# Exponentials one batch ahead and the combine one behind, a tanh gate, and staged convolution input

## What was changed

In body i the logits and exponentials are now those of batch i+2, the dispatch that of i+1, hidden layer and projection those of i, and the combine that of i-1. E_ch and E_cl become the two halves of one tile E_cp, both made by GpSimd and turned by one DMA transpose a batch. The combine's row sum comes from a column of ones in proch in place of the activations' accumulator. xTh is copied by ScalarE, all of slots_n by VectorE. The gate is made from tanh(z/2) in place of exp, add, reciprocal and multiply, with the factor 0.5 put into the output weights. In the convolution VectorE first copies each group of u into a contiguous buffer, which the matmuls read. The PSUM banks are dealt out anew, and xn, xTh and xTl have one buffer. The diff, cut to its core (of new function bodies only the added lines are shown):

```diff
-            return (bankH[:, 0, :], bankH[:, 1, :], bankM[:, 0, :], bankH[:, 0, :])[k]
+            return (bankA[:, :], bankS[:, 0, :], bankS[:, 1, :], bankP[:, :])[k]
...
+        def staged(g):
+            r = g % STAGES
+            return E_cp[:, r // 2, r % 2, :, :].rearrange("p t (c s n) -> p (t c) s n", s=2, n=2 * NB)
...
+            def transpose_weights(base, n):
+                if base + n > 1:
+                    sp.wait_ge(out_ps, base + n - 1)
+                sp.wait_ge(Ecl_s, base + n + 1)
+                sp.dma_start_transpose(E_cT[:, n % 2, :, :, :, :].rearrange("p a t s n -> p (a t s) n"),
+                                       E_cp[:, n % 2, :, :, :].rearrange("p a t s -> p (a t s)")).then_inc(EcT_s[n % 2], 16)
...
             def xn_parts(base, i, par, has):
-                if has(2):
-                    pool.wait_ge(xn_s, i + (base + 3))
+                nxt = 1 - par
+                if has(2):
+                    pool.wait_ge(Ec_s[TT - 1], i + (base + 3))
                     if has(0):
-                        pool.wait_ge(slots_ps, i + (base + 1))
-                    pool.tensor_tensor(xnh[:, par, :, 0:D], xn[:, par, :, :],
+                        pool.wait_ge(EcT_s[par], turned(base, i, par))
+                if has(3):
+                    pool.wait_ge(xn_s, i + (base + 4))
+                    if has(1):
+                        pool.wait_ge(slots_ps, i + (base + 2))
+                    pool.tensor_tensor(xnh[:, nxt, :, 0:D], xn[:, :, :],
                                        zero[:, :].unsqueeze(2).to_broadcast([P, TT, D]), ALU.add).then_inc(xnh_s, 1)
-                    pool.wait_ge(xnh_s, i + (base + 3))
-                    pool.tensor_tensor(xnl[:, par, :, :], xn[:, par, :, :], xnh[:, par, :, 0:D], ALU.subtract)\
+                    pool.wait_ge(xnh_s, i + (base + 4))
+                    pool.tensor_tensor(xnl[:, nxt, :, :], xn[:, :, :], xnh[:, nxt, :, 0:D], ALU.subtract)\
                         .then_inc(xnp_s, 1)
+            def combine_parts(base, i, par, has):
+                if has(2):
+                    pool.tensor_copy(E_cp[:, par, 0, :, :], E_c[:, :, :]).then_inc(Ech_s, 1)
+                    pool.wait_ge(Ech_s, i + (base + 3))
+                    pool.tensor_tensor(E_cp[:, par, 1, :, :], E_c[:, :, :], E_cp[:, par, 0, :, :], ALU.subtract)\
+                        .then_inc(Ecl_s, 1)
+            def mixer_tokens(i, nxt, has):
+                pool.wait_ge(mvar_s, 2 * i)
+                pool.tensor_tensor(mix_scale[:, nxt, :], mix_var[:, 0, nxt, :], mhalf[:, 0:TT],
+                                   ALU.pow).then_inc(mscale_s, 1)
+                pool.wait_ge(mscale_s, i)
+                if has(-2):
+                    pool.wait_ge(mT_ps, i - 1)
+                centred(xc[:, :, :], i - 1, xc_s, i)
+                pool.tensor_tensor(xm[:, :, :], xc[:, :, :], mix_scale[:, nxt, :].unsqueeze(2).to_broadcast([P, TT, D]),
+                                   ALU.mult).then_inc(xm_s, 1)
+                pool.tensor_tensor(rstd[:, bass.ds((i - 1) * TT, TT)], mix_var[:, 1, nxt, :], mhalf[:, 0:TT],
+                                   ALU.pow).then_inc(rstd_s, 1)
...
             def body1(i, par, has):
+                ffn_scale(0, i, par, has)
+                if i_is(i, -3):
+                    decay()
                 if i_is(i, 0):
                     pool.wait_ge(n2_s, 1)
                     pool.tensor_tensor(nrm[:, :], n2[:, :], mhalf[:, 0:1], ALU.pow).then_inc(nrm_s, 1)
+                xn_parts(0, i, par, has)
                 if i_is(i, -2):
                     pool.wait_ge(b2_s, 1)
                     pool.tensor_tensor(rb[:, :], b2[:, :], mhalf[:, 0:1], ALU.pow).then_inc(rb_s, 1)
+                    w1_parts()
+                combine_parts(0, i, par, has)
+                if has(-1):
+                    mixer_tokens(i, 1 - par, has)
...
+            def exps_and_copies(base, i, has):
+                if has(2):
+                    if has(1):
+                        act.wait_ge(slots_ps, i + (base + 2))
                     for t in range(TT):
+                        act.wait_ge(Ld_ps[t], i + (base + 3))
                         e = act.activation(E_dh[:, t, :], bankL[:, t, :], ACT.Exp)
                     e.then_inc(Edh_s, 1)
                 if has(1):
+                    act.wait_ge(sT_ps, i + (base + 2))
+                    act.activation(sTh[:, :], bankS[:, 0, :], ACT.Copy).then_inc(sTh_s, 1)
+                if has(2):
+                    if has(1):
+                        act.wait_ge(Edl_s, i + (base + 2))
                     for t in range(TT):
                         act.activation(E_d[:, t, :], bankL[:, t, :], ACT.Exp).then_inc(Ed_s[t], 1)
+                if has(3):
+                    act.wait_ge(xT_ps, i + (base + 4))
+                    act.activation(xTh[:, :], bankT[:, base // NB, 0:SEQ], ACT.Copy).then_inc(xTh_s, 1)
+            def projected(base, i):
+                act.wait_ge(proc_ps, i + (base + 1))
+                act.activation(proch[:, :, 0:D], bankP[:, :].rearrange("p (s d) -> p s d", d=D), ACT.Copy)\
+                   .then_inc(proch_s, 1)
             def body1(i, par, has):
                 if has(0):
+                    gelu(0, i, range(HT))
                 if has(-2):
                     act.wait_ge(mT_ps, i - 1)
+                    act.activation(mT[:, :], bankT[:, 0, :], ACT.Copy).then_inc(mT_s, 1)
+                if has(2):
+                    combine_weights(0, i, has)
+                exps_and_copies(0, i, has)
                 if has(-2):
+                    uz = bankT[:, 1, :].rearrange("p (h r c) -> p h r c", h=2, r=2)
                     act.wait_ge(uz_ps, i - 1)
                     act.activation(u_part(0, i - 2), uz[:, :, 0, :], ACT.Copy).then_inc(uh_s, 1)
                     if has(-3):
+                        act.wait_ge(z_s, i - 2)
+                    act.activation(sig[:, :, :], uz[:, :, 1, :], ACT.Tanh, scale=0.5).then_inc(tanh_s, 1)
+                if has(0):
+                    projected(0, i)
...
+            def mixer_inputs(i):
+                uz = bankT[:, 1, :].rearrange("p (h r c) -> p h r c", h=2, r=2)
+                dve.wait_ge(uh_s, i - 2)
+                dve.wait_ge(tanh_s, i - 2)
+                dve.tensor_tensor(u_part(1, i - 3), uz[:, :, 0, :], u_part(0, i - 3), ALU.subtract).then_inc(u_s, 1)
+                dve.scalar_tensor_tensor(out=z[:, :, bass.ds(i - 3, 1), :].rearrange("p h o c -> p h (o c)"),
+                                         in0=sig[:, :, :], scalar=1.0, in1=uz[:, :, 1, :],
+                                         op0=ALU.add, op1=ALU.mult).then_inc(z_s, 1)
+            def update_x(base, i):
+                dve.wait_ge(out_ps, i + base)
+                dve.reciprocal(rrow[:, :], out_bank[:, :, D]).then_inc(rrow_s, 1)
+                dve.wait_ge(rrow_s, i + base)
+                dve.tensor_scalar(hrrow[:, :], rrow[:, :], cscale[:, 0:1], None, ALU.mult).then_inc(hrrow_s, 1)
+                dve.wait_ge(hrrow_s, i + base)
+                for t in range(TT):
+                    n = (i - 1) * TT + t
+                    e = dve.scalar_tensor_tensor(out=tile(n), in0=out_bank[:, t, 0:D].unsqueeze(1),
+                                                 scalar=hrrow[:, t:t + 1], in1=tile(n), op0=ALU.mult, op1=ALU.add)
+                e.then_inc(x_s, 1)
...
+                side = not first and has(3)
+                if has(-1):
+                    dve.wait_ge(proch_s, i + base)
+                    dve.tensor_tensor(procl[:, :, :], bankP[:, :].rearrange("p (s d) -> p s d", d=D),
+                                      proch[:, :, 0:D], ALU.subtract).then_inc(proc_s, 1)
                 if first and i_is(i, 0):
                     in_rows()
                 if first and i_is(i, 2):
                     bias_parts()
+                if first and has(-3):
+                    mixer_inputs(i)
...
+                if side:
+                    dve.wait_ge(resb_s, i + 4)
+                    dve.wait_ge(o_ps, i + 4)
+                    dve.tensor_tensor(upd[:, :, :], bankT[:, 1, 0:SEQ].rearrange("p (h d) -> p h d", h=2),
+                                      resb[:, :, :], ALU.add).then_inc(upd_s, 1)
+                    dve.wait_ge(upd_s, i + 4)
+                    dve.tensor_scalar(updc[:, :, :], upd[:, :, :], CLIP, -CLIP, ALU.min, ALU.max).then_inc(updc_s, 1)
+                    dve.wait_ge(updc_s, i + 4)
+                    dve.tensor_tensor(tile((i + 3) * TT, TT), tile((i + 3) * TT, TT), updc[:, :, :], ALU.add)\
+                       .then_inc(mixed, 1)
+                    dve.wait_ge(mixed, i + 4)
+                if first and i_is(i, -3):
+                    slots_scale()
+                if has(2):
+                    dve.wait_ge(L_ps, i + (base + 3))
+                    dve.reduce_max(rowmax[:, :], bankL[:, :, :], AX).then_inc(rmax_s, 1)
+                    dve.wait_ge(rmax_s, i + (base + 3))
```

(199 more changed lines are left out.)

606 lines of the change are left out of this document (167 added, 439 removed).

## The program it belongs to

```python
def ffn(x, gamma_x, gamma_slot, slot_embeds, w1, w2):     # x layer-normed by the caller
    xn, se = rms_norm(x, gamma_x), rms_norm(slot_embeds, gamma_slot)
    logits = jnp.einsum('bsd,etd->bset', xn, se)
    dispatch = jax.nn.softmax(logits, axis=1)
    slots = jnp.einsum('bsd,bset->betd', xn, dispatch)
    h = jax.nn.gelu(slots @ w1, approximate=False)
    processed = h @ w2
    combine = jax.nn.softmax(logits.reshape(b, s, e * t), axis=-1)
    return jnp.einsum('bnd,bsn->bsd', processed.reshape(b, e * t, d), combine)

def mixer(x, ...):
    xn = (x - mu) * rsqrt(var + 1e-05) * ln_g + ln_b
    x_proj, z = split(xn @ in_w.T + in_b)
    y = causal_convolution(x_proj, kernel(A_log, B_param, C_param, log_dt))   # per channel, 256 steps
    return jnp.clip((y * silu(z)) @ out_w.T + out_b + residual, -10.0, 10.0)

x = x + 0.5 * ffn(layernorm(x)); x = x + mixer(layernorm(x)); x = x + 0.5 * ffn(layernorm(x))
```

## Baseline

| | before |
|---|---|
| median of 3 runs | 1034.11 us (1033.79 to 1034.86) |
| the profiled execution | 1034.54 us, span 1032.7 us |
| PE, PEld busy | 963.7 us (93%), 875.0 us (85%) |
| DVE busy | 823.0 us (80%) |
| ACT busy | 789.7 us (76%) |
| POOL busy | 378.3 us (37%) |
| costliest group | L1205, projection matmuls, 275.4 us |
| table loads on ACT, L633 and L640 | 82.1 us and 79.5 us |
| E_cl on DVE, L953 | 91.0 us, 1421 ns each |
| E_ch on ACT, L662 | 69.4 us, 1085 ns each |

### Profiler output for the unedited kernel

How to read it: one execution, slowest core, us unless ns; L and a number is a source line. 1 busy time by engine, 2 the same in 40 slices (tenths; PEclk the granted TensorE clock), 3 DMA queues, 4 the chain that set the end, 5 groups by cost and what they waited for, 6 DMA issues and landing times.

```text
span 1032.7 us, 24591 instructions
## 1 busy us (share of the span) xinstructions
PE 963.7 (93%) x8853; PEld 875.0 (85%) x8853; DVE 823.0 (80%) x2155; ACT 789.7 (76%) x1422; POOL 378.3 (37%) x501
## 2 busy tenths in 40 slices
PE   3979999999999999999899699999999999999997
PEld 3768889988899988998799588888888888888886
DVE  6979999999999999996300788888888888888863
ACT  6758888888888888887222388888888888888885
POOL 4754333333333333322200633444443334444210
PEclk9989999999999999999555699999999999999999
DMA  8302322232111111114950011222221212222212
GB/s 206 51 21 50 81 67 65 71 81 61 41 32 29 41 41 41 40 23 98 237 157 1 19 34 42 51 51 51 51 51 36 51 41 51 51 51 51 50 38 52
DMA packets 188996, 60.75 MB, mean 59 GB/s; under 512 B 137504, under 2 KB 188832, under 8 KB 188960
## 3 DMA queue, kind: packets, MB, share of 16 engines
q1 hardware_dynamic: 188528, 60.14, 24.7%
q10 hardware_dynamic: 432, 0.13, 0.1%
HBM read 22.31 MB, written 4.39 MB: 26 GB/s over the span
## 4 chain that ended last, share of the span: by engine, by line
PE 34%; issue 31%; POOL 13%; ACT 12%; DVE 4%; POOLq 1%; DVEq 0%; ACTq 0%
PE bankH L1165 4%; ACT L640 4%; POOL xc L511 4%; PE bankM L996 3%; ACT E_c L640 3%; ACT E_dh L647 3%; PE bankH L318 3%; DVE procl L897 2%; PE bankH L320 2%; PE bankH L319 2%; POOL mix_scale L551 2%; ACT proch L651 2%; POOL rstd L540 2%; POOL xnl L529 2%; POOL xnh L526 2%
## 5 line engine op out<-in xcount | busy, mean ns | idle before, releaser
L1205 PE MATMUL bankH<-w2s,hT 128*128 128x128 f32 x2048 | 275.4, 278 | 0.0
L1205 PEld LDWEIGHTS bankH<-w2s,hT 128*128 128x128 f32 x2048 | 248.3, 192 | 0.4
L518 POOL TENSOR_TENSOR scale_x<-floor_var,mhalf 128x2 f32<-128x2 f32 x64 | 44.9, 702 | 463.0 <-DVE floor_var L914 462.9
L633 ACT ACTIVATE hT<-bankH 128x512 f32<-128x512 f32 x192 | 114.8, 598 | 46.4 <-PE bankH L320 33.6
L897 DVE TENSOR_TENSOR procl<-bankH,proch 128x512 f16<-128x512 f32 x64 | 44.3, 692 | 91.9 <-ACT proch L651 91.9
L640 ACT ACTIVATE E_c<-bankL,nrowmax 128x512 f32<-128x512 f32 x128 | 86.8, 683 | 7.9 <-DVE nrowmax L828 7.1
L953 DVE SCALAR_TENSOR_TENSOR E_cl<-E_c,E_ch 128x1024 f16<-128x1024 f32 x64 | 91.0, 1421 | 0.0
L511 POOL TENSOR_TENSOR xc<-x,nmean 128x256 f32 (+1 forms) x64 | 85.2, 1331 | 15.7 <-DVE z L824 7.6
L1165 PE MATMUL bankH<-xnh,E_dh 128*128 128x129 f16 x512 | 66.9, 227 | 23.9 <-DVE procl L897 19.2
L318 PE MATMUL bankH<-sTh,w1h 128*128 128x512 f32 x192 | 80.3, 418 | 4.1 <-DVE sTl L956 3.8
L902 DVE TENSOR_TENSOR E_dl<-E_d,E_dh 128x512 f16<-128x512 f32 x128 | 82.2, 684 | 1.5 <-ACT E_d L655 1.5
(11 more groups left out here) (286 smaller groups left out, 2791.0 us busy)
## 6 DMA issues: line engine op xcount, KB each, us to landing
toep_early<-resp_dram SPq DMA_DIRECT2D x20, 512.0 KB, 4.6
toep_late<-resp_dram SPq DMA_DIRECT2D x12, 512.0 KB, 6.3
x<-in_L_attn_x SPq DMA_DIRECT2D x8, 512.0 KB, 7.3
out_x<-x SPq DMA_DIRECT2D x32, 128.0 KB, 2.1
E_cTh<-E_ch SPq DMA_TRANSPOSE x64, 2.7
E_cTl<-E_cl SPq DMA_TRANSPOSE x64, 2.8
raw_w<-in_L_ffn_w SPq DMA_DIRECT2D x2, 256.0 KB, 6.1
raw_se<-in_L_ffn_slot_embeds SPq DMA_DIRECT2D x1, 256.0 KB, 6.0
```

The costliest lines, as they stand in the source:

```text
L633: act.activation(hT[:, k, :], h_bank(k), ACT.Gelu).then_inc(gelu_s[k], 1)
L1205: e = pe.matmul(bankH[:, 1, s * D:(s + 1) * D], hT[:, k, s * P:(s + 1) * P], w2s[:, k, :], start=(k == 0 and s == 0), stop=(k == HT - 1), ...
```

## On the chip

New time over old: 1.0059, so slower.

The changed kernel takes 1040.85 us (1038.97 to 1041.26) against 1034.48 us before: the ratio is 1.0059, with a 95% interval of 1.0041 to 1.0076, so the change made the kernel 0.6% slower. The profiled execution has a span of 1039.4 us.

A forecast was written before the change was run, and what follows sets the result against it. TensorE was taken to pace both FFN loops, with GpSimd's work lengthening the first. 1034 - 14 - 22 + 18 gave 1016 us, or near 995 at TensorE's pace; the forecast was 1006, range 984 to 1036.

The forecast's parts named there:

- a sum of 1016: Whole kernel: 1034 less 14 (second loop), less 22 (convolution), plus 18 (first loop) gives 1016 us.
- the 995 of a first loop at TensorE's pace: First loop: if GpSimd's copy is quicker than its subtraction, the loop closes at TensorE's pace and the time is near 995 us.
- hiding TensorE's wait for procl: Second loop: other matmuls hide the dispatch matmuls' wait for procl, about 0.56 us a batch; gain 0.45 a batch, 14 in all.
- strided columns cost two cycles: Convolution: u read at a stride costs 1.7 ns a column at 1.2 GHz; contiguous staging takes 64 us to 42, minus 22.
- the 55 ns a matmul at the low clock: Convolution: expected time per matmul from staged, contiguous columns, over 768 matmuls, down from one in 83 ns.
- a ring through GpSimd: First loop: dependences through GpSimd, TensorE and VectorE take close to 14.9 us a batch, 0.6 longer than now, plus 18 us.
- the prediction's own sum: First loop, per batch: 1.3 + 4.6 + 2.6 on GpSimd, 3.9 on TensorE, 2.3 on VectorE, close to 14.9 us with handovers.
- The strongest way to slower: First loop: GpSimd's two operations take 4 us each beside busy VectorE, ring 18 us, time about 1090; slower had chance 0.12.

## Afterwards

### Why the prediction was wrong

The forecast was 1006 us (984 to 1036), taken between a sum of 1016 and the 995 of a first loop at TensorE's pace; 1040.85 was measured, on the other side of no change.

**The main cause.** GpSimd's new subtraction, which makes the low part of the combine weights in 2.1 us a batch with two inputs read from SBUF, holds up VectorE's operations that read SBUF. In the first loop these stand on the way to the next matmul: VectorE's E_dl (low part of the dispatch weights), then its procl (low part of the projection), then TensorE. With the subtraction replaced in its place by 1.6 us of work that writes and hardly reads, the kernel took 991.85 us (a single run) in place of 1040.85: 49 us less. 33 of them are in the steady first loop (393.1 us against 360.0), 7 in the second (416.4 against 409.1), 3.5 behind the last batch's maxima and 5 before batch 5. With all the work kept, the subtraction moved only in the first loop, on GpSimd but a few operations later, past the reach of E_dl, gave 1006.56 us; made by VectorE in both loops, 996.68 us. In all three the 128x512 subtraction E_dl has a median of 688 ns in the first loop, where the changed kernel has one of 2268.

The Trainium skill states this in "SBUF — State Buffer", section "Who interferes with whom": a VectorE instruction with two SBUF inputs contends with a GpSimd instruction that reads SBUF, and not with one that only writes it; the one that issues second blocks until the first is done. The traces agree: 2.87 us for the pair of E_dl beside a reading subtraction, 1.29 beside memsets. The traces have it even for four elements, at the end of the second loop of the changed kernel:

```profile
1007.96 2.12 POOL L544 TENSOR_TENSOR E_cp<-E_c,E_cp 128x1024 f16<-128x1024 f32 x1
1008.01 2.09 DVE L940 TENSOR_TENSOR ncolmax<-ncm 128x4 bf16<-128x4 f32 x1
...
1010.24 0.61 PE L1094 MATMUL bankL<-identb,ncolmax 128*128 128x128 bf16 x8 [1.98 <-DVE ncolmax L940]
```

An operation on 4 elements of each partition, 164 ns by its median, starts 0.05 us behind GpSimd's and ends with it, and TensorE waits 1.98 us for it.

**Step by step.**

- *The second loop, 14 us gained by hiding TensorE's wait for procl.* Right in kind. Measured: 9.8 us over 31 steps in the changed kernel, and 17.1 (426.2 to 409.1) with the reading subtraction replaced. TensorE has no wait for procl left from 600 to 1000 us, and is idle for 7.6 us there in place of 16.3.
- *The convolution, 22 us gained because strided columns cost two cycles.* Right in kind and too small: the stage fell by 32.8 us, and by 31.4 with staging as the only change (ratio 0.9704). The mis-sized term is the 55 ns a matmul at the low clock.
- *The first loop, 18 us lost to a ring through GpSimd.* This is the step that failed. The sum let GpSimd's two new operations cost their own time (4.6 us) on a ring of dependences of 14.9 us a batch, and let them run freely beside VectorE. That its size, +0.6 us a batch, is near the measured +0.87 is luck, for the ring does not set the loop. The two operations measured 1.04 and 2.13 us there, which by the prediction's own sum gives 14.9 - 4.6 + 3.2 = 13.5 us, below TensorE's 13.8. In the changed kernel GpSimd stands idle for 1.7 us a batch behind them, waiting for VectorE. And with GpSimd busy for 1.6 of the 2.1 us in the same place, but hardly reading, the loop runs at 13.85 us, 0.40 less than before, with TensorE busy for all of 300 us. What the runs show in place of the ring is VectorE held up by GpSimd's reads, 1.3 us a step (15.12 against 13.85) where there was a gain of 10 us to be had over the loop.
- *The term that was missing: filling and draining.* The sum had no line for the ends of the two loops. With the exponentials one batch further ahead and the combine one behind, two bodies more lie between the last batch's maxima and its result. With the reading subtraction replaced, the stretch from there to the convolution is 11.3 us longer than before (43.3 against 32.0) and the one to the end of the kernel 7.6 (30.6 against 23.0). The starts did not shrink by as much: -2.8 us in the second loop and +1.2 to batch 5 of the first. Together the ends cost about 17 us. They are read from the stages; that the depth of the pipeline is their cause is argued and wasn't tried by itself.
- *The strongest way to slower, GpSimd's two operations at 4 us each.* The culprit was named, the mechanism not: GpSimd's own time stayed small, and what grew was VectorE's.

Without the reading subtraction the stages thus give 10.4 us gained in the first loop, 17.1 in the second and 32.6 in the convolution, less the 17 of the ends, about 43 us; the spans differ by 42.7. Not all hold-up is gone even there: in the second loop E_dl takes 0.91 us on average (0.68 before), and the second of each pair, of 1.15 us, starts while GpSimd's subtraction xnl runs.

The gate by tanh brought no table load of its own (62 and 61 loads after, 64 and 62 before), and replaced three passes of VectorE, the reciprocal of 1.75 us among them, by one; its own share wasn't measured.

### What to carry to other kernels

Work moved from a full engine to an idle one is free only if the idle one does not read through what the full one needs. Look for VectorE operations with two SBUF inputs in the window where a long GpSimd operation runs, and put that operation where VectorE works from PSUM, or leave it on VectorE if that takes less time there (1.22 us against 2.14 in the first loop here). Price the ends of a deeper pipeline beside its steady step: here they came to 12.5 us in the first loop and 4.8 in the second, beside steady gains of 10.4 and 17.1. A matmul with few columns read at a large stride is worth a copy into a contiguous buffer, which as the only change took the kernel from 1034.3 to 1003.8 us.

### What the runs showed of the hardware

- One input is enough for some operations of VectorE. The clip of 128x256 f32 (a tensor_scalar from SBUF to SBUF) took 277 ns before and has a median of 1554 ns in the changed kernel's second loop, where GpSimd's subtraction is under way:

```profile
705.51 2.16 POOL L544 TENSOR_TENSOR E_cp<-E_c,E_cp 128x1024 f16<-128x1024 f32 x1
...
706.27 1.55 DVE L912 TENSOR_SCALAR sig<-upd 128x256 f32<-128x256 f32 x1
```

- For this clip a GpSimd that only writes is enough. With the subtraction replaced by memsets its median is 901 ns, and it ends 0.15 us behind the memset, as it ended 0.15 us behind the subtraction above; with GpSimd's subtraction gone to VectorE it took 0.29 us. The two-input E_dl did not wait for a memset (1.29 us a pair):

```profile
704.63 0.92 POOL L548 MEMSET E_cp<- 128x992 f16 x1
...
704.74 0.96 DVE L915 TENSOR_SCALAR sig<-upd 128x256 f32<-128x256 f32 x1
```

- A reduction from PSUM beside the same GpSimd subtraction keeps its 1.22 us; here with the subtraction moved behind the mixer's tokens:

```profile
311.66 2.14 POOL L542 TENSOR_TENSOR E_cp<-E_c,E_cp 128x1024 f16<-128x1024 f32 x1
312.42 1.22 DVE L927 TENSOR_REDUCE rowmax<-bankL 128x2 f32<-128x1024 f32 x1 [1.80 <-PE bankL L322]
```

- With contiguous columns the granted clock rose in the convolution (0.50 to a mean of 0.90), though TensorE was busy for a smaller part of it (21.9 of 30 us, against 56.8 of 58 before).
- TensorE's idle time in the convolution of the changed kernel is not a wait for a Toeplitz load. It lies in four gaps of 0.9 to 2.7 us, 7.4 in all, behind matmuls 268, 395, 522 and 648, in the middle of a group, where the program waits for nothing. Within 1.8 us of the start of each the queue for instructions moved 16 KB (and twice more without a gap), while the DMA engines were busy for 92% of the time. That TensorE waited for its instructions there would fit and wasn't tried.
